# A closing projection and normalisation: its bias, split weights and first split batch made during the attention ahead of it, its rows normalised by the scalar engine in PSUM

### What is the reference?

```python
scores = scores + encoder_attention_mask[:, :, None, :, :]
attn = jax.nn.softmax(scores, axis=-1)
out = jnp.einsum('bkgls,bksd->bkgld', attn, v)
out = out.transpose(0, 3, 1, 2, 4).reshape(b, l, H)
out = out @ Wo + bo
x = out + hidden_state
mu = jnp.mean(x, axis=-1, keepdims=True)
var = jnp.var(x, axis=-1, keepdims=True)
return (x - mu) * jax.lax.rsqrt(var + EPS) * gamma + beta
```

### What does the change do?

In the attention, the sync queue also loads the row vectors, the closing weights and the output of batch 0 in quarters; GpSimd rounds each quarter, subtracts for the low part, and adds the output bias to `x_res`, one tile in each of the first 16 units. These tiles live across both stages. In `out_norm` TensorE begins with batch 0 at once, every batch has its own split tiles, ScalarE writes the normalised rows into the PSUM bank that the projection has left, VectorE multiplies by gamma in the bank and adds beta into `x_res`, and these two steps stand between the additions for the next batch. The last batch is stored in four parts. The core of the diff (declarations, the call and unchanged helpers left out):

```diff
+            def load_raw(c):
+
+                if c:
+                    sp.wait_ge(s_rlo, c)
+                if c == FT:
+                    for p in range(2):
+                        sp.wait_ge(s_st[p], 16 * HPG * (G // 2))
+                sp.dma_start(raw[:, :], dram["w_o"][:, 2, c, :] if c < FT else spill["o"][0, c - FT]).then_inc(s_raw, 16)
...
+            sp.dma_start(row[:, :, :], dram["row2"].to_broadcast((P, 3, D))).then_inc(s_row, 16)
+            load_raw(0)
...
+                if n < FT:
+                    load_raw(n)
+                if 2 * G + FT > n >= 2 * G:
+                    load_raw(n - 2 * G + FT)
...
+                if n == 0:
+                    pool.wait_ge(s_row, 16)
+                c = n if n < FT else n - 2 * G + FT
+                if n < FT or 2 * G <= n < 2 * G + FT:
+                    hi, lo = (wo_hi, wo_lo) if c < FT else (o_hi, o_lo)
+                    pool.wait_ge(s_raw, 16 * (c + 1))
+                    pool.tensor_copy(hi[:, c % FT, :], raw[:, :]).then_inc(s_rhi, 1)
+                    pool.wait_ge(s_rhi, c + 1)
+                    pool.tensor_tensor(lo[:, c % FT, :], raw[:, :], hi[:, c % FT, :], ALU.subtract).then_inc(s_rlo, 1)
+                if n < B * QT:
+                    pool.tensor_tensor(x_res[:, n // QT, n % QT, :], x_res[:, n // QT, n % QT, :], row[:, 0, :], ALU.add).then_inc(s_bo, 1)
...
-            sp.dma_start(w_o[:, :, :], dram["w_o"][:, 2]).then_inc(s_wo, 16)
-            sp.dma_start(o_f[0][:, :, :], spill["o"][0].rearrange("g p t -> p g t")).then_inc(s_o[0], 16)
-            sp.dma_start(row[:, :, :], dram["row2"].to_broadcast((P, 3, D))).then_inc(s_row, 16)
-            sp.dma_start(o_f[1][:, :, :], spill["o"][1].rearrange("g p t -> p g t")).then_inc(s_o[1], 16)
-            for b in range(2, B):
-                sp.wait_ge(s_olo, FT * (b - 1))
+            def load(b):
                 sp.dma_start(o_f[b % 2][:, :, :], spill["o"][b].rearrange("g p t -> p g t")).then_inc(s_o[b % 2], 16)
-            for b in range(B):
+
+            load(1)
+            load(2)
+            sp.wait_ge(s_olo, FT)
+            load(3)
+            for b in range(B - 1):
                 sp.wait_ge(s_end, QT * (b + 1))
                 sp.dma_start(spill["x"][b], x_res[:, b, :, :]).then_inc(s_x, 16)
-            sp.wait_ge(s_x, 16 * B)
+            for qt in range(QT):
+                sp.wait_ge(s_end, QT * (B - 1) + qt + 1)
+                sp.dma_start(spill["x"][B - 1][:, qt, :], x_res[:, B - 1, qt, :]).then_inc(s_x, 16)
+            sp.wait_ge(s_x, 16 * (B - 1 + QT))
...
-            pe.wait_ge(s_wolo, 1)
             for b in range(B):
-                pe.wait_ge(s_olo, FT * (b + 1))
+                if b:
+                    pe.wait_ge(s_olo, FT * b)
                 for qt in range(QT):
                     if b >= 2:
-                        pe.wait_ge(s_xadd, QT * (b - 2) + qt + 1)
+                        pe.wait_ge(s_end, QT * (b - 2) + qt + 1)
                     of = slice(qt * P, qt * P + P)
                     for g in range(FT):
-                        last = three(pe, bank[QT * (b % 2) + qt][:, :], o_hi[b % 2][:, g, of], o_lo[b % 2][:, g, of], wo_hi[:, g, :], wo_lo[:, g, :], g == 0, g == FT - 1)
+                        last = three(pe, bank[QT * (b % 2) + qt][:, :], o_hi[b][:, g, of], o_lo[b][:, g, of], wo_hi[:, g, :], wo_lo[:, g, :], g == 0, g == FT - 1)
                     last.then_inc(s_pro, 1)
 
         @block.scalar
         def _(act):
-            act.wait_ge(s_wo, 16)
-            act.copy(wo_hi[:, :, :], w_o[:, :, :]).then_inc(s_wohi, 1)
+            def high_o(b):
+                act.wait_ge(s_o[b % 2], 16 * ((b + 1) // 2))
+                for g in range(FT):
+                    act.copy(o_hi[b][:, g, :], o_f[b % 2][:, g, :]).then_inc(s_ohi, 1)
+
+            def normalise(b):
+                act.wait_ge(s_shift, b + 1)
+                for qt in range(QT):
+                    act.activation(bank[QT * (b % 2) + qt][:, :], x_res[:, b, qt, :], ACT.Identity,
+                                   bias=shift[b % 2][:, qt, :], scale=rstd[b % 2][:, qt, :]).then_inc(s_xn, 1)
+
+            high_o(1)
+            high_o(2)
+            high_o(3)
             for b in range(B):
-                act.wait_ge(s_o[b % 2], 16 * (b // 2 + 1))
-                if b >= 2:
-                    act.wait_ge(s_pro, QT * (b - 1))
-                for g in range(FT):
-                    act.copy(o_hi[b % 2][:, g, :], o_f[b % 2][:, g, :]).then_inc(s_ohi, 1)
+                normalise(b)
 
         @block.gpsimd
         def _(pool):
-            pool.memset(power[:, :, :], -0.5).then_inc(s_power, 1)
-
-            def out_bias(b):
-                for qt in range(QT):
-                    last = pool.tensor_tensor(x_res[:, b, qt, :], x_res[:, b, qt, :], row[:, 0, :], ALU.add)
-                last.then_inc(s_bo, 1)
-
             def low_o(b):
                 for g in range(FT):
-                    pool.wait_ge(s_ohi, FT * b + g + 1)
-                    pool.tensor_tensor(o_lo[b % 2][:, g, :], o_f[b % 2][:, g, :], o_hi[b % 2][:, g, :], ALU.subtract).then_inc(s_olo, 1)
-
-            low_o(0)
-            pool.wait_ge(s_row, 16)
-            out_bias(0)
-            low_o(1)
-            out_bias(1)
-            pool.wait_ge(s_power, 1)
-            for b in range(B):
+                    pool.wait_ge(s_ohi, FT * (b - 1) + g + 1)
+                    pool.tensor_tensor(o_lo[b][:, g, :], o_f[b % 2][:, g, :], o_hi[b][:, g, :], ALU.subtract).then_inc(s_olo, 1)
+
+            def root(b):
                 pool.wait_ge(s_var, b + 1)
                 pool.tensor_tensor(rstd[b % 2][:, :, :], rstd[b % 2][:, :, :], power[:, :, :], ALU.pow).then_inc(s_rstd, 1)
-                if b + 2 < B:
-                    low_o(b + 2)
-                    out_bias(b + 2)
+
+            pool.memset(power[:, :, :], -0.5).then_inc(s_power, 1)
+            low_o(1)
+            pool.wait_ge(s_power, 1)
+            root(0)
+            low_o(2)
+            root(1)
+            low_o(3)
+            root(2)
+            root(3)
 
         @block.vector
         def _(dve):
-            dve.wait_ge(s_wohi, 1)
-            dve.tensor_tensor(wo_lo[:, :, :], w_o[:, :, :], wo_hi[:, :, :], ALU.subtract).then_inc(s_wolo, 1)
+            def attended(b, qt):
+                dve.wait_ge(s_pro, QT * b + qt + 1)
+                dve.tensor_tensor(x_res[:, b, qt, :], x_res[:, b, qt, :], bank[QT * (b % 2) + qt][:, :], ALU.add).then_inc(s_xadd, 1)
+                dve.wait_ge(s_xadd, QT * b + qt + 1)
+                dve.bn_stats(stats[:, qt, :], x_res[:, b, qt, :]).then_inc(s_bn, 1)
 
             def moments(b):
-                dve.wait_ge(s_bo, b + 1)
-                for qt in range(QT):
-                    dve.wait_ge(s_pro, QT * b + qt + 1)
-                    dve.tensor_tensor(x_res[:, b, qt, :], x_res[:, b, qt, :], bank[QT * (b % 2) + qt][:, :], ALU.add).then_inc(s_xadd, 1)
-                    dve.wait_ge(s_xadd, QT * b + qt + 1)
-                    dve.bn_stats(stats[:, qt, :], x_res[:, b, qt, :]).then_inc(s_bn, 1)
+                if b >= 2:
+                    dve.wait_ge(s_xn, QT * (b - 1))
                 for qt in range(QT):
                     dve.wait_ge(s_bn, QT * b + qt + 1)
                     dve.bn_aggr(mv[b % 2][:, qt, :], stats[:, qt, :]).then_inc(s_mv, 1)
                 dve.wait_ge(s_mv, QT * (b + 1))
                 dve.tensor_scalar(rstd[b % 2][:, :, 0:1], mv[b % 2][:, :, 1:2], 1e-6, None, ALU.add).then_inc(s_var, 1)
 
-            def normalise(b):
+            def mean_scaled(b):
                 dve.wait_ge(s_rstd, b + 1)
+                dve.scalar_tensor_tensor(shift[b % 2][:, :, 0:1], mv[b % 2][:, :, 0:1], -1.0, rstd[b % 2][:, :, 0:1], ALU.mult, ALU.mult).then_inc(s_shift, 1)
+
+            def closed(b, qt):
+                at = QT * b + qt + 1
+                of = bank[QT * (b % 2) + qt]
+                dve.wait_ge(s_xn, at)
+                dve.tensor_tensor(of[:, :], of[:, :], row[:, 1, :], ALU.mult).then_inc(s_mul, 1)
+                dve.wait_ge(s_mul, at)
+                dve.tensor_tensor(x_res[:, b, qt, :], of[:, :], row[:, 2, :], ALU.add).then_inc(s_end, 1)
+
+            for b in range(B):
                 for qt in range(QT):
-                    dve.tensor_scalar(x_res[:, b, qt, :], x_res[:, b, qt, :], mv[b % 2][:, qt, 0:1], rstd[b % 2][:, qt, 0:1], ALU.subtract, ALU.mult).then_inc(s_xn, 1)
-                for qt in range(QT):
-                    dve.wait_ge(s_xn, QT * b + qt + 1)
-                    dve.tensor_tensor(x_res[:, b, qt, :], x_res[:, b, qt, :], row[:, 1, :], ALU.mult).then_inc(s_mul, 1)
-                for qt in range(QT):
-                    dve.wait_ge(s_mul, QT * b + qt + 1)
-                    dve.tensor_tensor(x_res[:, b, qt, :], x_res[:, b, qt, :], row[:, 2, :], ALU.add).then_inc(s_end, 1)
-
-            for b in range(B):
+                    attended(b, qt)
+                    if b and qt == 0:
```

(37 more changed lines are left out.)

### What does the profiler show before the change?

How to read it: one execution, slowest core, us unless ns; L and a number is a source line. 1 busy time by engine, 2 the same in 40 slices (tenths; PEclk the granted TensorE clock), 3 DMA queues, 4 the chain that set the end, 5 groups by cost and what they waited for, 6 DMA issues and landing times. The chain is left out here.

```text
span 5124.9 us, 74528 instructions
## 1 busy us (share of the span) xinstructions
PE 4483.5 (87%) x27968; PEld 2799.4 (55%) x27968; DVE 2983.8 (58%) x4439; ACT 2353.8 (46%) x3645; POOL 2006.7 (39%) x1783
## 2 busy tenths in 40 slices
PE   8997799969997799969996999999994788888887
PEld 7886444427785344437885777777773333333332
DVE  2113577734543677725443888888885176655672
ACT  2112377752223477742224888888881122222121
POOL 1112477754523577755334000000003265545462
PEclk9998799989998799989997999999997777888888
DMA  5442433312222333312223111111102100010101
GB/s 205 161 154 101 123 95 101 97 57 86 94 88 75 107 98 97 94 60 95 87 78 129 29 31 52 31 47 28 31 25 104 58 17 30 29 58 33 50 33 49
DMA packets 213149, 386.43 MB, mean 75 GB/s; under 512 B 34496, under 2 KB 78400, under 8 KB 205344
## 3 DMA queue, kind: packets, MB, share of 16 engines
q1 hardware_dynamic: 212768, 381.22, 23.4%
HBM read 278.33 MB, written 102.76 MB: 74 GB/s over the span
## 5 line engine op out<-in xcount | busy, mean ns | idle before, releaser
L730 DVE CUSTOM_DVE_ANT_0 at_unused<-at_score,at_mask 128x1024 f32<-128x1024 f32 x512 | 607.0, 1215 | 294.7 <-PE at_score L556 237.5
L711 ACT ACTIVATE at_probs_t<-at_flat,at_key_bias 128x512 f32<-128x512 f32 x1024 | 649.2, 685 | 265.4 <-PE at_flat L574 255.4
L642 POOL TENSOR_TENSOR at_pair<-at_probs_t 128x512 f32<-128x512 f32 x512 | 642.0, 1287 | 161.5 <-ACT at_probs_t L711 150.8
L1037 DVE CUSTOM_DVE_ANT_0 at_probs<-at_score,at_mask 128x1024 f32<-128x1024 f32 x512 | 617.5, 1220 | 108.5 <-PE at_score L888 82.4
L903 PE MATMUL at_half<-at_ident,at_probs 128*128 128x128 f32 x4096 | 568.9, 283 | 58.0 <-issue 44.0
L996 ACT ACTIVATE at_probs<-at_probs,at_low 128x1024 f32<-128x1024 f32 x512 | 594.3, 1161 | 0.2 <-DVE at_low L1037 0.2
L903 PEld LDWEIGHTS at_half<-at_ident,at_probs 128*128 128x128 f32 x4096 | 452.7, 144 | 186.2 <-DVE at_probs_t L1027 93.2
L574 PE MATMUL at_flat<-at_q_st,at_k_st 128*128 128x512 f32 x1024 | 422.4, 454 | 31.6 <-ACT at_probs_t L711 18.1
L2104 POOL TENSOR_TENSOR mix_y<-mix_r_t,mix_state 128x512 f32<-128x512 f32 x256 | 327.2, 1280 | 302.7 <-DVE mix_state L2229 241.1
L992 ACT COPY at_probs_t<-at_half 128x512 f32<-128x512 f32 x608 | 348.4, 590 | 164.8 <-PE at_half L903 157.1
L981 POOL COPY at_v<-at_v_all 128x128 f32<-128x128 f32 x32 | 9.4, 296 | 973.7 <-PE at_head_out L918 973.7
(11 more groups left out here) (250 smaller groups left out, 8499.1 us busy)
## 6 DMA issues: line engine op xcount, KB each, us to landing
at_k_st<-spill_k SPq DMA_DIRECT2D x384, 128.0 KB, 2.6
at_q_st<-spill_q SPq DMA_DIRECT2D x576, 64.0 KB, 2.3
ff_w_fc<-in_w_fc SPq DMA_DIRECT2D x128, 256.0 KB, 2.7
ff_w_pr<-in_w_pr SPq DMA_DIRECT2D x128, 256.0 KB, 3.0
mix_w_big<-in_m_big SPq DMA_DIRECT2D x32, 1024.0 KB, 4.8
spill_k<-kv_k_hi SPq DMA_DIRECT2D x72, 256.0 KB, 2.0
spill_k<-kv_k_lo SPq DMA_DIRECT2D x72, 256.0 KB, 2.3
spill_v<-kv_v_st SPq DMA_DIRECT2D x72, 256.0 KB, 2.0
```

The lines of the kernel that those rows point to most:

```text
L642: last = pool.tensor_tensor(pair[(4 * n + kp) % 3][:, j, :], probs_t[2 * kp % 4][:, j, :], probs_t[(2 * kp + 1) % 4][:, j, :], ALU.add)
L711: act.activation(probs_t[k % 4][:, j, :], flat[j % 2][:, :], ACT.Exp, bias=key_bias[:, col:col + 1], scale=-1.0).then_inc(s_exp, 1)
L730: dve.tensor_tensor_reduce(out=unused[t % 2][:, :], in0=buffer(n, t)[:, :], in1=mask[b % 2][:, :], scale=1.0, scalar=3.0e38, op0=ALU.add, ...
L1037: dve.tensor_tensor_reduce(out=probs[t % RING][:, :], in0=score[:, t % 2, :], in1=mask[b % 2][:, t // HPG, :], scale=1.0, scalar=3.0e38, o ...
```

### What were the times without the change?

| what | value |
|---|---|
| time, median of 3 | 5123.62 us (5123.6 to 5130.14) |
| profiled execution, its own time | 5126.78 us |
| span of the profile | 5124.9 us |
| busy over the span: TensorE, VectorE, ScalarE, GpSimd | 87%, 58%, 46%, 39% |
| GpSimd busy from 2880 to 3855 us, in the shared attention | 39.85 of 975 us |
| last matmul of the shared attention begins | 3863.31 us |
| first load of the closing stage is issued | 3870.24 us |
| first eight closing matmuls, 3884.38 to 3887.91 us | 3.53 us |
| twelve later ones, from a bank's addition at 3891.77 to the next at 3894.49 us | 2.72 us |
| last VectorE instruction of the closing stage ends | 3957.23 us |
| first load of the time mixing is issued | 3962.89 us |

### Did it help?

The kernel now needs 0.54% less time.

| what | before | after |
|---|---|---|
| time, median (6 runs each) | 5128.06 us (5123.6 to 5130.14) | 5099.75 us (5091.66 to 5108.84) |
| ratio after to before | 1 | 0.9946, 95% interval 0.9933 to 0.9959 |
| profiled execution, its own time, and span | 5126.78, 5124.9 us | 5093.76, 5091.9 us |
| first load of the closing stage | 3870.24 us | 3864.80 us |
| first load of the time mixing | 3962.89 us | 3927.48 us |

The whole is 28.3 us shorter by the medians, and the interval of the ratio leaves out 1; the closing stage is 29.96 us shorter by the two profiles. Entered at a different time, the stage has to be read from its own first load. Four instants divide it: the first load, VectorE's first bank addition, the end of VectorE's last instruction, and the first load of the next stage.

A forecast was written before the change was run, and what follows sets the result against it. VectorE's four operations per tile were to bound the closing stage after TensorE's earlier start: three batches end near 3922, last rows 3930, hand-over 3935, 28 us less; with 1 us allowed for the attention, 5097 us, range 5087 to 5110.

The forecast's parts named there:

- TensorE starts at once, and batch 0 takes about 12.5 us: Closing stage: TensorE can start at about 3870.3 instead of waiting until 3884.38; batch 0's variance stands near 3885.
- Four VectorE operations of 0.69 us per tile, a batch in some 12 us: Closing stage: bank add, statistics, gamma and beta at 0.69 us each; with moments some 12 us a batch, above TensorE's 10.9.
- VectorE passes over SBUF are slow beside GpSimd: Closing stage before the change: four multiplies take 6.87 us while GpSimd works, against 2.49 us for a pass alone.
- The attention bears GpSimd's work for nothing: Attention: 32 moved GpSimd operations of about 1.29 us, 41 us over 975 us, expected free beside VectorE's masking; 1 us allowed.
- The hand-over, 5 us: End of closing stage: store and hand-over, 5.66 us before, end near 3935 because only a quarter batch is stored last.
- The feared way to slower: Attention: VectorE's work stretched beside GpSimd, GpSimd's to 54 us, some 35 us lost, giving 5131 us; chance of slower 0.04.

### Why was the prediction right?

The prediction was 5097 us in a range of 5087 to 5110; 5099.75 us were measured, against 5128.06 us before. The main cause is the closing stage, which takes 62.69 us instead of 92.65 us, and it has two nearly equal halves: TensorE starts with the stage, so that VectorE's first bank addition comes 4.79 us after the first load instead of 18.98 us; and VectorE's run from there to its last instruction takes 54.01 us instead of 68.01 us. The hand-over to the next stage gives the last 1.77 us. The steps hold one by one, so the hit is not luck; that the whole came within 3 us of the forecast is in part, for the stage was entered up to 8.5 us earlier or later from one profile to another, with the same code ahead of it.

**TensorE starts at once, and batch 0 takes about 12.5 us.** Right. The first matmul begins 0.03 us after the first load; the addition of batch 0's last tile begins 12.95 us after it. With the work made ahead put back alone, the first addition comes after 19.60 us, the stage takes 77.34 us, 14.65 us more, and the kernel 5108.83 us: this half is shown.

**Four VectorE operations of 0.69 us per tile, a batch in some 12 us.** Right. Counted from the stage's first load, the prediction had batch 0's variance at 14.7 us, the last batch's near 51.7 and the last row near 59.7; they came at 14.9, 51.1 and 58.8 us. The later batches' variances follow one another at 13.1, 12.0 and 11.2 us. With VectorE normalising in SBUF again, in three passes and the old order, and all else kept, its run takes 63.70 us, the stage 73.62 us, 10.93 us more, and the kernel 5104.37 us: 9.69 of the 14.00 us of this half are shown to come with the rows, and the other 4.31 us were gone already with the work moved ahead.

**VectorE passes over SBUF are slow beside GpSimd.** Right, and there are two ways out of it. Two VectorE operations with both inputs in SBUF took 1.80 and 1.66 us beside GpSimd's subtractions; the same two with one input in a bank took 0.68 and 0.69 us. With the rows in SBUF, moving GpSimd's bias into the attention is worth 4.3 us of VectorE's run; with the rows in banks it is worth nothing (53.51 us with the bias in the stage, 54.01 us without). The Trainium skill, "SBUF — State Buffer", section "SBUF: two separate sides", states that VectorE and GpSimd share one port pair as an exclusive lock: a VectorE operation takes it when it runs in a two-port mode, or when it has two SBUF inputs and the GpSimd operation reads SBUF, and whichever of the two starts first keeps it for its whole instruction. By that rule the bank keeps VectorE's multiplies and additions out of it, and these durations agree. The two parts put back singly cost 14.65 and 10.93 us of the stage, 25.6 together (0.7 to 0.8 us of each is a longer start of TensorE at its lower clock, which neither part explains); the 4.4 us that are missing to 29.96 are about this waiting on the bias, which either part removes by itself.

**What in the second half is the pass, and what the bank.** The prediction did not part them. With ScalarE writing the rows into SBUF, VectorE's run took 55.80 us: 7.9 us of the step from 63.70 come from ScalarE taking one of three passes, in the new order (1.2 us of it is less waiting beside GpSimd, 3.1 us lost instead of 4.3), and 1.79 us net from the bank. The pass and the order were not tried apart; VectorE idles about as long in its run before (9.0 us) as after (8.8 us), which speaks for the pass.

**The attention bears GpSimd's work for nothing.** Right: 1 us was allowed. GpSimd's 32 moved operations take 35.8 us there (41 were estimated, since the rounding copies take 0.62 us, not 1.29), and VectorE's masking stays at 1220 ns. From the first masking to the last the attention took 1058.3, 1059.5 and 1056.2 us in three profiles with the moved work, and 1061.2 and 1055.6 us in two without it, which could not show a single microsecond but would show ten.

**The hand-over, 5 us.** Mis-sized by a little: with the last batch stored in quarters it took 3.89 us, against 5.66 us before. Three more profiles with the quarters had 3.89 to 4.39 us, one of them with the rows normalised as before; the quarters were not taken back alone.

**The feared way to slower**, VectorE's attention work stretched beside GpSimd for 35 us, did not occur: a masking beside a moved subtraction took 1.22 us, and the subtraction 1.28 us. The masking reads the scores from PSUM and the mask from SBUF, one SBUF input; that this is the reason is likely, and was not tried with both in SBUF.

### What carries over to other kernels?

Where a stage begins with loads and splits that nothing in the stage before holds up, the time until its first matmul can be had for the length of that preparation, if an engine lies idle there: here 36 us of GpSimd time, hidden in the attention, bought 14 us. Where VectorE ends a stage, count its passes over each tile first: one of three given to an idle ScalarE, with the others done between the next batch's additions, was worth some 8 us; keeping one input in PSUM beside a busy GpSimd gave less than 2 us here, and gives only as much as the passes that fall beside GpSimd would lose. Read such a change within its stage: the profiles of this program entered the closing stage anywhere from 3861.72 to 3870.24 us, whatever was changed, which hides effects of a few microseconds in the whole.

### What did the runs show of the hardware?

VectorE and GpSimd took turns, one operation each, when both read two inputs from SBUF. Before the change, the multiplies (DVE) and the subtractions (POOL) started alternately, each 1.70 us after the one before on its own engine:

```profile
3914.44 1.73 POOL L1479 TENSOR_TENSOR on_o_lo<-on_o_f,on_o_hi 128x512 fp32r<-128x512 f32 x1
3914.95 1.77 DVE L1518 TENSOR_TENSOR x_res<-x_res,on_row 128x512 f32<-128x512 f32 x1
3916.14 1.74 POOL L1479 TENSOR_TENSOR on_o_lo<-on_o_f,on_o_hi 128x512 fp32r<-128x512 f32 x1
3916.65 1.77 DVE L1518 TENSOR_TENSOR x_res<-x_res,on_row 128x512 f32<-128x512 f32 x1
```

That is a little under 1.88 us, the sum of the 0.62 and 1.26 us that they take alone (2.49 and 5.05 us for four).

A VectorE multiply or addition with an input in PSUM took no longer than one in SBUF: 0.68 to 0.70 us in both places. What counted was whether the next operation waits for its result: in the changed kernel the addition at 3888.91 us started 0.71 us after the multiply that it needs, and the next tile's bank addition, which needs neither, started 0.61 us after that; independent passes over SBUF took 2.49 us for four, 0.62 us each.

Not every VectorE operation with a single tensor input is spared. With VectorE normalising in SBUF again, four tensor_scalar passes took 2.94 us, against 1.92 us for four later ones. The three beside GpSimd's root took 0.54 or 0.55 us each, and the fourth, beside a subtraction, 1.57 us. The row statistics, which read one SBUF tile too, took 0.69 us beside a subtraction and 0.69 us alone.
